# A selective-scan stage whose skip term, gate and C spread move to other engines

## The chip, the cores and the metric

One core of one Trainium2 chip runs the whole program. The metric is device time in microseconds (us) of one execution. The five engines run their own instruction lists in order and meet only at semaphores: TensorE (PE, with its weight loads as PEld), VectorE (DVE), ScalarE (ACT), GpSimd (POOL) and SyncE (SP), which here only issues transfers.

## The reference, cut to what matters

Two layers work on 4 images of 64x64 positions with 128 channels. The change is in the first mixer, which runs a Mamba block over each image twice (channels in two orders), 4096 steps each, with 256 inner channels d and 16 states n:

```python
u = silu(conv(x @ W_in[:256].T) + conv_b)        # 4 taps
x_dbl = u @ W_x.T                                # holds dt_low, B and C
dt = softplus(dt_low @ W_dt.T + b_dt)
h = exp(dt * A) * h + (dt * u) * B               # per step, per d and n
y = einsum('bdn,bn->bd', h, C) + u * D_skip
out = y * silu(z) @ W_out.T                      # z is the other half of x @ W_in
```

Everything after the mixer (a norm, an expert layer, a recurrent sweep over rows and columns, a spectral convolution) is the same in both programs.

## The kernel before, in words

`mamba_stage` works on tiles of 512 positions. A loop of 16 rounds (`PAIRS`) has four tiles (`q`) written out, so 64 tiles in all; a tile is called U and the one after it V. A tile has 32 groups n (`GROUPS`): group n holds four states and 32 channels, j = n // 8 says which four states (`QUADS`), k = n % 8 which 32 channels. Each engine's list is written out by hand as the body of one tile: a loop over n, with further work hung at chosen n. So "n = 10 on PE" is a place in PE's list, and another place in time than n = 10 on ACT.

For each group of U:

- PE turns four 128x128 blocks of the products dt*u*B into the bank `inject` (`make_inject`, L421; three banks, made two groups ahead).
- ACT makes `decay` = exp(dt*A) from `dt_rep` (`make_decay`, L595; six buffers, four groups ahead). L595 for n = 28 to 31 already serves V's first four groups, and can only start when scans 30 and 31 of U are over, since the buffers are the same.
- DVE scans: `scan`, L698, one TENSOR_TENSOR_SCAN.
- POOL keeps the last column as `carry` (`keep`, L792) and multiplies by C (`weigh`, L799, from `c_rep`).
- PE sums four such groups into `y_bank` (`add_up`, L431). A scan of group n = 0 waits for `add_up` of the sixth four of the tile before, because it overwrites that part of `h`.
- The products are made on DVE (`make_prod`, L689, two of 1024 elements for each j) and ACT (L587, eight of 256 for each j).

In between, the front of V is made: on PE the tap products, z, x_dbl, dt (`front_conv` L368, `front_z` L379, `front_x` L384, `front_dt` L391) into the two banks of `front` and the bank `misc`; on ACT `act_silu` (L531, four tiles, with a table load ahead and behind), `act_x` (L538, the copy of x_dbl), `act_b`, `act_dt`, `act_exp` and `act_ln` (L565); on DVE `correct` (L675); on POOL `steps_dt` (L786, L788), which ends dt. SP then stores dt to DRAM (L340) and loads it back repeated over partitions as `dt_rep` (L346, 32 transfers of 64 KB). `make_dtu` (L680), `turn_dtu` (L410) and `copy_dtu` (L577) bring dt*u to `dtu_t`, from which V's products are made.

C reaches `c_rep` by four matmuls with a selecting matrix (`spread_c`, L403) and four copies on ACT (`copy_c`, L570). `misc` is used seven times in a tile: z, B, and C and dt*u in turns.

The end of the tile before is made inside U: `end_y` (DVE, n = 5, L706) adds u*D to `y_bank`, `end_gate` (POOL, n = 5, L803) multiplies by the gate, `out_proj` (PE, n = 17, L440) projects, `end_skip` (DVE, L719) and `store` (POOL) bring it home. `act_silu` on ACT at n = 7 waits for both `end_y` and `end_gate`:

```python
act.wait_ge(y_ready, V + 1)
act.wait_ge(gated, V)
```

and `turn_b` on PE at n = 10 waits for `act_x`, which stands at n = 10 on ACT; PE's next turn of products stands behind it.

## Time and profile before

| | |
|---|---|
| median of 3 runs | 8301.86 us (8300.84 to 8304.58) |
| the profiled execution | 8299.05 us |
| its span in the trace | 8297.3 us |
| first and last scan of the mixer | 177.4 us and 4649.8 us |
| mean granted TensorE clock | 0.912 |
| busy over the span | PE 80%, DVE 66%, ACT 54%, POOL 48% |

The profile is one execution. Busy times leave out DMA issues and semaphore instructions. In a timeline row the number in brackets is how long the engine sat idle before the row, and the name behind it what ended that. The mixer is a little more than half of the time; the other half is not touched.

### The profile page before, as it was taken

To read this page: it belongs to the slowest core of one execution; us is meant where nothing else is said; L and a number is where in the kernel's file an instruction comes from. 1 tells how busy PE (TensorE), PEld (TensorE's weight loads), DVE (VectorE), ACT (ScalarE), POOL (GpSimd) and SP (SyncE) were. 2 spreads that over 40 slices of the span, in tenths; PEclk is the share of its full clock that TensorE was granted. 3 is DMA by queue.
4 is the path that set the end of the run, shared out by engine and by line. 5 is a ranking of instruction groups with operands and counts; after the bars stand their busy time and mean duration, and the time that the engine had idled before them with its cause. 6 is when DMAs were issued, how large, how long until landed. Compare 5 with 4: busy or idle time off the path is not lost. (4 is left out here: it accounts for less than half of the span.)

```text
span 8297.3 us, 162622 instructions
## 1 busy us (share of the span) xinstructions
PE 6667.1 (80%) x54862; PEld 4312.6 (52%) x54862; DVE 5439.8 (66%) x6202; ACT 4521.9 (54%) x7719; POOL 3952.9 (48%) x4328
## 2 busy tenths in 40 slices
PE   5777777777777777777777689899998568999996
PEld 2333333333333333333333344699996327888883
DVE  4888888888888888888888568411113246666664
ACT  3777777777777777777777411233333134444441
POOL 1888888888888888888888400000000000000000
PEclk8888888888888888888888899999999789999998
DMA  1111111111111111111111100000000342222226
GB/s 62 39 39 39 39 39 39 39 39 39 39 39 39 39 39 38 37 37 38 38 37 38 64 5 0 12 0 0 0 0 0 125 162 59 65 65 61 63 63 188
DMA packets 295487, 374.16 MB, mean 45 GB/s; under 512 B 60592, under 2 KB 190000, under 8 KB 290864
## 3 DMA queue, kind: packets, MB, share of 16 engines
q1 hardware_dynamic: 294992, 368.56, 15.0%
q8 instruction: 189, 3.10, 0.2%
q14 instruction: 306, 2.51, 0.1%
HBM read 256.18 MB, written 112.20 MB: 44 GB/s over the span
## 5 line engine op out<-in xcount | busy, mean ns | idle before, releaser
L698 DVE TENSOR_TENSOR_SCAN mamba_h<-mamba_decay,mamba_carry,mamba_inject 128x512 f32<-128x512 f32 x2048 | 2511.4, 1263 | 669.7 <-PE mamba_inject L421 436.6
L799 POOL TENSOR_TENSOR mamba_h<-mamba_h,mamba_c_rep 128x512 f32<-128x512 f32 x2048 | 2658.9, 1298 | 160.4
L421 PE MATMUL mamba_inject<-sb_ident,mamba_prod 128*128 128x128 f32 x8200 | 1424.7, 306 | 827.6 <-DVE mamba_h L698 755.2
L421 PEld LDWEIGHTS mamba_inject<-sb_ident,mamba_prod 128*128 128x128 f32 x8200 | 1039.9, 155 | 1881.9 <-DVE mamba_h L698 1227.1
L595 ACT ACTIVATE mamba_decay<-mamba_dt_rep,sb_a_log 128x512 f32<-128x512 f32 x2052 | 1438.1, 713 | 765.2 <-DVE mamba_h L698 763.7
L1159 PE MATMUL sweep_bank<-sweep_run,sb_sweep 128*128 128x128 f32 x9000 | 1007.9, 274 | 16.5 <-DVE sweep_run L1176 16.5
L1159 PEld LDWEIGHTS sweep_bank<-sweep_run,sb_sweep 128*128 128x128 f32 x9000 | 1007.1, 191 | 17.3 <-DVE sweep_run L1176 17.3
L792 POOL TENSOR_TENSOR mamba_carry<-mamba_h,mamba_zero 128x1 f32<-128x1 f32 x2048 | 818.1, 399 | 386.4 <-DVE mamba_h L698 384.9
L587 ACT ACTIVATE mamba_prod<-mamba_dtu_t,mamba_b_t 128x256 f32<-128x256 f32 x2056 | 966.6, 494 | 0.0
L689 DVE TENSOR_TENSOR mamba_prod<-mamba_dtu_t,mamba_b_t 128x1024 f32<-128x1024 f32 x514 | 948.3, 1845 | 3.7 <-ACT mamba_dtu_t L577 3.7
L1822 DVE COPY spectral_g<-spectral_g_bank 128x1024 f32<-128x1024 f32 x512 | 626.4, 1224 | 346.9 <-PE spectral_g_bank L1803 336.0
L1839 ACT ACTIVATE spectral_g<-spectral_g_bank 128x1024 f32<-128x1024 f32 x512 | 524.0, 1023 | 601.5 <-PE spectral_g_bank L1803 601.5
L1183 DVE TENSOR_TENSOR sweep_run<-sweep_part,wide 128x128 f32<-128x128 f32 x500 | 168.6, 337 | 842.4 <-ACT sweep_part L1195 842.4
L1803 PE MATMUL spectral_g_bank<-spectral_phi,m_stack 96*128 96x128 bf16 x8192 | 552.8, 220 | 54.2 <-DMA spectral_phi<-phi_hat 39.1
L431 PE MATMUL mamba_y_bank<-mamba_h,sb_sum_sel 128*32 128x512 f32 x4104 | 595.7, 656 | 0.0
L1766 PE MATMUL spectral_y_bank<-spectral_g,spectral_x 128*16 128x128 f32 x16640 | 554.4, 274 | 0.8 <-issue 0.7
L1803 PEld LDWEIGHTS spectral_g_bank<-spectral_phi,m_stack 96*128 96x128 bf16 x8192 | 459.6, 98 | 168.5 <-issue 141.1
L368 PE MATMUL mamba_front<-mamba_x_in,sb_conv_w 128*128 128x512 f32 x1056 | 505.0, 601 | 34.5 <-ACT mamba_x_in L520 34.5
L1766 PEld LDWEIGHTS spectral_y_bank<-spectral_g,spectral_x 128*16 128x16 f32 x16640 | 409.4, 96 | 70.6 <-issue 22.8
L1198 ACT ACTIVATE wide<-sweep_run 128x128 f32 x500 | 183.2, 366 | 347.3 <-DVE sweep_run L1183 347.3
L1195 ACT ACTIVATE sweep_part<-sweep_bank,sb_sweep_b 128x128 f32<-128x128 f32 x500 | 183.6, 367 | 315.3 <-PE sweep_bank L1159 315.3
L403 PE MATMUL mamba_misc<-mamba_x_dbl,sb_spread_c 128*128 128x512 f32 x518 | 290.7, 644 | 8.0 <-ACT mamba_c_rep L570 7.3
(255 smaller groups left out, 7372.8 us busy)
## 6 DMA issues: line engine op xcount, KB each, us to landing
mamba_dt_rep<-dt_kept SPq DMA_DIRECT2D x2080, 64.0 KB, 1.9
dt_kept<-mamba_dt SPq DMA_DIRECT2D x65, 512.0 KB, 2.8
y_within<-spectral_y SPq DMA_DIRECT2D x264, 64.0 KB, 1.9
spectral_y_t<-y_within SPq DMA_DIRECT2D x66, 256.0 KB, 3.8
yhat<-spectral_z SPq DMA_DIRECT2D x33, 512.0 KB, 2.8
uhat<-forward_out SPq DMA_DIRECT2D x8, 2048.0 KB, 7.7
spectral_a<-uhat SPq DMA_DIRECT2D x32, 512.0 KB, 4.5
inverse_rows<-yhat SPq DMA_DIRECT2D x8, 2048.0 KB, 10.9
```

The costliest lines, as they stand in the source:

```text
L421: mm = nc.tensor.transpose(inject[:, n % 3, C * t:C * (t + 1)], prod[:, j % 2, t, k].rearrange("p n c -> p (n c)"), consts["ident"][:])
L431: mm = nc.tensor.matmul(y_bank[32 * k:32 * (k + 1), half], w["sum_sel"][:], h[:, PARTS * (b % 3) + k], start=(j == 0), stop=(j == QUADS - ...
L587: nc.scalar.activation(prod[:, j % 2, t, :, part], dtu_by_32[:, t], ACT.Identity, scale=b_t[:, q % 2, t, n:n + 1]).then_inc(prod_act, 1)
L595: nc.scalar.activation(decay[:, n % DECAYS], dt_rep[:, k], ACT.Exp, scale=neg_a[:, n:n + 1]).then_inc(decayed, 1)
L689: nc.vector.tensor_tensor(prod[:, j % 2, :, :, part], dtu_by_32, factor, ALU.mult).then_inc(prod_dve, 1)
L698: nc.vector.tensor_tensor_scan(h[:, PARTS * (b % 3) + k], decay[:, n % DECAYS], inject[:, n % 3], carry[:, v, n:n + 1], ALU.mult, ALU.add) ...
L792: nc.gpsimd.tensor_tensor(carry[:, v, n:n + 1], h[:, PARTS * (n // PARTS % 3) + n % PARTS, NT - 1:NT], zero[:], ALU.add).then_inc(carried, 1)
L799: nc.gpsimd.tensor_tensor(h[:, at], h[:, at], c_rep[:, j], ALU.mult).then_inc(weighed, 1)
L1159: mm = nc.tensor.matmul(bank[:, g, 0:G * SIDE], w["sweep"][:, k, j], run[:, slot, g * G:(g + 1) * G, j:j + SIDE], start=(j == 0), stop=(j ...
L1766: mm = nc.tensor.matmul(y_bank[32 * tile:32 * tile + ROWS, c // 4 % 2, c % 4], x[:, f, first:first + ROWS], g[:, half, part, f], start=(pa ...
L1803: mm = nc.tensor.matmul(g_bank[:, c % 2, e], m_stack[:, h, BUILD * c + e], phi[:, h], start=True, stop=True)
L1822: copy(g[:, h, :, :, BUILD * c:BUILD * (c + 1)].rearrange("d r f e -> d (r f) e"), g_bank[:, c % 2].rearrange("d e r f -> d (r f) e")).the ...
```

## The change

- **u D.** `end_y` goes. Two matmuls with a diagonal matrix of D (`skip_u`, PE, n = 6 and 7) put u*D into `y_bank` as the first term, and `add_up` adds to it.
- **The gate.** `end_gate` is now on DVE at n = 4: two multiplications of `gate` by the bank. POOL has none.
- **C.** The four matmuls and four copies go. ACT's queue stores C (16x512) to DRAM (`keep_c`, n = 9) and loads it back in four transfers that repeat each of four rows over 32 partitions (`spread_c`, ACT n = 19, 21, 31, and 6 of the next tile). `act_x` waits until all four have landed, POOL's `weigh` for the one it reads.
- **dt.** The 32 loads of `dt_rep` become 8, each of 32 rows repeated four times. `steps_dt` is split: POOL's `subtract` (n = 14) does one of the two, from before the logarithm; `make_dt` on DVE (n = 19) adds the logarithm, which ACT now writes to `front`. `out_proj` therefore waits for `make_dt`.
- **Places.** Silu stands at n = 5 on ACT (was 7), its first two tiles wait for neither gate nor y; x_dbl at 9 (10). On PE z stands at 2 and 4 (5, 8), x_dbl at 6 (9), the two dt matmuls at 11 and 12 (both 10), `out_proj` at 18 (17), the order matmul at 19 (24), the taps at 25, 27, 29, 31 (25, 26, 28, 29). DVE's products are at n % 8 = 1 and 3 (0, 3).

The core of the diff, per function:

```diff
-COLUMNS = (("gamma", 0, 1), ("beta", 1, 1), ("conv_b", 2, 2), ("b_dt", 4, 2), ("d", 6, 2), ("s", 8, 2))
+CONV_AT = {25: (0, (0, 1)), 27: (0, (2, 3)), 29: (1, (0, 1)), 31: (1, (2, 3))}
+COLUMNS = (("gamma", 0, 1), ("beta", 1, 1), ("conv_b", 2, 2), ("b_dt", 4, 2), ("s", 6, 2))
...
-                    for part in range(PARTS):
-                        sp.dma_start(dt_rep[32 * part:32 * (part + 1), k],
-                                     dt_dram[32 * k:32 * (k + 1)]).then_inc(dt_loaded[k], 16)
+                    src = dt_dram[32 * k:32 * (k + 1)].unsqueeze(0).to_broadcast([PARTS, 32, NT])
+                    sp.dma_start(dt_rep[:, k], src).then_inc(dt_loaded[k], 16)
...
+            def skip_u(U, q, half):
+                if half == 0:
+                    pe.wait_ge(gated, U + 1)
+                nc.tensor.matmul(y_bank[:, half], w["d"][:, half], u[:, q % 2, half], start=True, stop=False,
+                                 skip_group_check=True).then_inc(skipped, 1)
...
             def out_proj(U, V):
                 pe.wait_ge(gated, U + 1)
                 pe.wait_ge(corrected, V + 1)
+                pe.wait_ge(dt_ready, V + 1)
...
             def act_silu(V, q, first=False):
                 if not first:
-                    act.wait_ge(y_ready, V + 1)
-                    act.wait_ge(gated, V)
+                    act.wait_ge(skipped, 2 * V - 1)
                 for k in range(4):
+                    if k == 2 and not first:
+                        act.wait_ge(gated, V)
...
             def act_x(V, first=False):
                 act.wait_ge(fronted, 8 * V + 6)
                 if not first:
-                    act.wait_ge(misc_made, MISC * V)
+                    act.wait_ge(c_stored, 16 * V)
+                    for j in range(QUADS):
+                        act.wait_ge(c_loaded[j], 16 * V)
...
+            def keep_c(V):
+                act.wait_ge(front_step, STEPS * V + 6)
+                nc.scalar.dma_start(c_dram, x_dbl[STATES:2 * STATES]).then_inc(c_stored, 16)
+
+            def spread_c(V, j):
+                act.wait_ge(weighed, GROUPS * V + BLOCKS_OF_32 * (j + 1))
+                act.wait_ge(c_stored, 16 * V + 16)
+                src = c_dram[PARTS * j:PARTS * (j + 1)].unsqueeze(1).to_broadcast([PARTS, 32, NT])
+                nc.scalar.dma_start(c_rep[:, j], src).then_inc(c_loaded[j], 16)
...
+            def make_dt(V):
+                dve.wait_ge(less, V + 1)
+                dve.wait_ge(front_step, STEPS * V + 13)
+                nc.vector.tensor_tensor(dt[:], dt[:], front[:], ALU.add).then_inc(dt_ready, 1)
...
+            def end_gate(U, q):
                 dve.wait_ge(summed, 8 * U + 3)
                 dve.wait_ge(out_ready, U + 2)
                 for half in range(2):
+                    e = nc.vector.tensor_tensor(y[:, half], gate[:, (q - 1) % 2, half], y_bank[:, half], ALU.mult)
+                e.then_inc(gated, 1)
...
+            def subtract(V):
+                pool.wait_ge(corrected, V + 1)
+                nc.gpsimd.tensor_tensor(dt[:], soft_pos[:], dt[:], ALU.subtract).then_inc(less, 1)
```

How the lists of instructions move, at three places. First ACT, around the silu of V: the last decays before it (n = 6 and 7 before, n = 4 and 5 now), then the first of its four tiles (`mamba_u`). Before:

```order
L595 ACTIVATE mamba_decay<-mamba_dt_rep,sb_a_log 128x512 [waits mamba_scanned]
L594 REGISTER_ALU
L595 ACTIVATE mamba_decay<-mamba_dt_rep,sb_a_log 128x512 [waits mamba_scanned]
L525 REGISTER_ALU
L526 REGISTER_ALU [waits mamba_y_ready]
L528 ISA [waits mamba_gated]
L531 ACT_TABLE_LOAD
L531 ACTIVATE mamba_u<-mamba_front,sb_columns 128x512 [waits mamba_fronted]
```

and now:

```order
L598 ACTIVATE mamba_decay<-mamba_dt_rep,sb_a_log 128x512 [waits mamba_scanned]
L590 ACTIVATE mamba_prod<-mamba_dtu_t,mamba_b_t 128x8x32
L520 ISA
L524 ISA [waits mamba_skipped]
L527 ACT_TABLE_LOAD
L527 ACTIVATE mamba_u<-mamba_front,sb_columns 128x512 [waits mamba_fronted]
L524 REGISTER_ALU
L527 ACTIVATE mamba_u<-mamba_front,sb_columns 128x512 [waits mamba_fronted]
L524 REGISTER_ALU [waits mamba_gated]
L527 ACTIVATE mamba_gate<-mamba_misc 128x512 [waits mamba_fronted]
```

The wait for the end of y is gone, and the one for the gate stands behind the two tiles of u.

Second PE, around the projection of the tile before (`mamba_front<-mamba_y`); `mamba_inject` is the turn of the products that the scans wait for. Before:

```order
L421 MATMUL mamba_inject<-sb_ident,mamba_prod 128x128 [waits mamba_scanned]
L421 MATMUL mamba_inject<-sb_ident,mamba_prod 128x128 x3
L440 MATMUL mamba_front<-mamba_y,sb_out_proj 128x512 [waits mamba_corrected,mamba_gated]
L441 MATMUL mamba_front<-mamba_y,sb_out_proj 128x512
L419 REGISTER_ALU
L421 MATMUL mamba_inject<-sb_ident,mamba_prod 128x128 [waits mamba_scanned]
```

and now:

```order
L441 REGISTER_ALU [waits mamba_gated]
L443 MATMUL mamba_front<-mamba_y,sb_out_proj 128x512 [waits mamba_dt_ready,mamba_corrected]
L444 MATMUL mamba_front<-mamba_y,sb_out_proj 128x512
L417 REGISTER_ALU
L419 MATMUL mamba_inject<-sb_ident,mamba_prod 128x128 [waits mamba_scanned]
L419 MATMUL mamba_inject<-sb_ident,mamba_prod 128x128 x3
L431 REGISTER_ALU
L433 MATMUL mamba_y_bank<-mamba_h,sb_sum_sel 32x512 [waits mamba_weighed]
L433 MATMUL mamba_y_bank<-mamba_h,sb_sum_sel 32x512 x3
L362 REGISTER_ALU
L363 ISA [waits mamba_skip_ready]
L363 MATMUL mamba_front<-wide,sb_order 128x512
```

The projection waits for the finished dt, and the order matmul, which waits for the skip behind the projection, stands one group later instead of seven.

Third SP, at the start of a tile's loads of `dt_rep`. Before:

```order
L340 DMA dt_kept<-mamba_dt 128x2x512 [waits mamba_dt_ready]
L341 ISA
L344 ISA [waits mamba_dt_stored]
L346 DMA mamba_dt_rep<-dt_kept 32x512 [waits mamba_decayed]
L346 DMA mamba_dt_rep<-dt_kept 32x512 x3
```

and now:

```order
L344 DMA dt_kept<-mamba_dt 128x2x512 [waits mamba_dt_ready]
L345 ISA
L348 ISA [waits mamba_dt_stored]
L350 DMA mamba_dt_rep<-dt_kept 128x1x512 [waits mamba_decayed]
L348 REGISTER_ALU
```

Four loads of 32 rows have become one into 128 partitions, eight times in a tile.

## Rows read from the trace of the kernel before

**Rows 1.** Busy time by engine, one tile of the mixer (start:end, length, engines, PEclk, DMA share, GB/s).

```profile
2066.60:2135.80 69.20, 51.62 (x245) 26.55 (x243) 57.30 (x48) 50.91 (x89) 61.01 (x67) 0.88 0.14 39
```

**Rows 2.** DVE's timeline in that tile (start, us, instruction, idle before and its releaser).

```profile
2066.59 1.28 DVE L698 TENSOR_TENSOR_SCAN mamba_h<-mamba_decay,mamba_carry,mamba_inject 128x512 f32<-128x512 f32 x1 [3.75 <-PE mamba_y_bank L431]
...
2068.90 3.61 DVE L698 TENSOR_TENSOR_SCAN mamba_h<-mamba_decay,mamba_carry,mamba_inject 128x512 f32<-128x512 f32 x3
2072.43 2.02 DVE L689 TENSOR_TENSOR mamba_prod<-mamba_dtu_t,mamba_b_t 128x1024 f32<-128x1024 f32 x1
...
2076.74 1.38 DVE L706 SCALAR_TENSOR_TENSOR mamba_y<-mamba_u,sb_columns,mamba_y_bank 128x512 f32<-128x512 f32 x2
...
2094.98 1.28 DVE L698 TENSOR_TENSOR_SCAN mamba_h<-mamba_decay,mamba_carry,mamba_inject 128x512 f32<-128x512 f32 x1 [4.61 <-PE mamba_inject L421]
...
2099.32 1.22 DVE L675 SCALAR_TENSOR_TENSOR mamba_dt<-mamba_dtu,mamba_front 128x1024 f32<-128x1024 f32 x1 [0.30 <-ACT mamba_dtu L561]
...
2111.40 1.23 DVE L680 TENSOR_TENSOR mamba_dtu<-mamba_dt,mamba_u 128x1024 f32<-128x1024 f32 x1 [2.25 <-POOL mamba_dt L788]
...
2130.78 1.28 DVE L698 TENSOR_TENSOR_SCAN mamba_h<-mamba_decay,mamba_carry,mamba_inject 128x512 f32<-128x512 f32 x1 [0.88 <-PE mamba_inject L421]
...
2135.80 1.28 DVE L698 TENSOR_TENSOR_SCAN mamba_h<-mamba_decay,mamba_carry,mamba_inject 128x512 f32<-128x512 f32 x1 [3.57 <-PE mamba_y_bank L431]
```

**Rows 3.** POOL's timeline in that tile.

```profile
2078.80 2.35 POOL L803 TENSOR_TENSOR mamba_y<-mamba_y,mamba_gate 128x1024 f32<-128x1024 f32 x1
...
2105.70 2.38 POOL L786 TENSOR_TENSOR mamba_soft_pos<-mamba_soft_pos,mamba_dtu 128x1024 f32<-128x1024 f32 x1
2108.15 3.21 POOL L788 TENSOR_TENSOR mamba_dt<-mamba_soft_pos,mamba_dt 128x1024 f32<-128x1024 f32 x1
```

**Rows 4.** ACT's timeline in that tile.

```profile
2072.65 0.58 ACT L570 ACTIVATE mamba_c_rep<-mamba_misc 128x512 f32<-128x512 f32 x1
...
2081.30 1.28 ACT L531 ACT_TABLE_LOAD   x1 [3.72 <-POOL mamba_y L803]
```

**Rows 5.** PE's timeline in that tile.

```profile
2080.41 1.94 PE L431 MATMUL mamba_y_bank<-mamba_h,sb_sum_sel 128*32 128x512 f32 x8
...
2090.57 1.11 PE L397 MATMUL mamba_misc<-sb_ident,mamba_x_dbl 128*128 128x128 f32 x4 [3.43 <-ACT mamba_x_dbl L538]
2091.48 3.03 PE L391 MATMUL mamba_front<-mamba_x_dbl,sb_dt_proj 128*128 128x512 f32 x4
...
2102.28 1.02 PE L440 MATMUL mamba_front<-mamba_y,sb_out_proj 128*128 128x512 f32 x2
...
2113.87 1.11 PE L421 MATMUL mamba_inject<-sb_ident,mamba_prod 128*128 128x128 f32 x4 [5.46 <-DVE mamba_h L698]
```

**Rows 6.** Busy time and clock of one stretch after PE's longest idle time.

```profile
2112.00:2114.00 2.00, 0.13 (x1) 0.13 (x2) 2.00 (x3) 0.18 (x2) 1.92 (x3) 0.50 0.72 266
```

**Rows 7.** SP's queue in that tile (start, us, issue).

```profile
2111.39 0.38 SPq L340 DMA_DIRECT2D dt_kept<-mamba_dt  x1
2114.72 15.77 SPq L346 DMA_DIRECT2D mamba_dt_rep<-dt_kept  x32
```

**Rows 8.** DMA issues (KB each, median us from issue to landing).

```profile
mamba_dt_rep<-dt_kept SPq DMA_DIRECT2D x2080, 64.0 KB, 1.9
...
matrices_raw<-in_m_all SPq DMA_DIRECT2D x8, 1024.0 KB, 4.8
...
sb_spread_c<-in_spread_c SPq DMA_DIRECT2D x1, 256.0 KB, 2.8
```

**Rows 9.** DMA share of 16 engines and GB/s, last two columns, in four stretches of transfers.

```profile
4.00:24.00 20.00, 0.00 (x0) 0.00 (x0) 0.00 (x0) 0.00 (x0) 0.00 (x0) 1.00 1.00 419
...
159.00:160.00 1.00, 0.68 (x4) 0.71 (x4) 0.17 (x1) 0.00 (x0) 0.00 (x0) 0.50 1.02 385
...
161.00:176.00 15.00, 13.35 (x23) 5.60 (x24) 2.51 (x3) 10.49 (x20) 0.00 (x0) 0.63 0.50 135
...
6588.00:6606.00 18.00, 7.08 (x32) 6.89 (x32) 2.48 (x2) 0.00 (x0) 0.00 (x0) 0.50 1.04 358
```

More of the change, by code:

```diff
@@ L313, in mamba_stage @@
         summed = s.sem("summed")
-        y_ready = s.sem("y_ready")
         gated = s.sem("gated")
+        c_stored = s.sem("c_stored")
+        c_loaded = [s.sem(f"c_loaded{j}") for j in range(QUADS)]
+        less = s.sem("less")
+        skipped = s.sem("skipped")
         out_ready = s.sem("out_ready")
@@ L386, in front_x, with front_dt @@
                                  stop=True).then_inc(fronted, 1)
-            def front_dt(V):
+            def front_dt(V, half):
                 pe.wait_ge(front_step, STEPS * V + 6)
-                for half in range(2):
-                    nc.tensor.matmul(front[:, half], w["dt"][:, half * C:(half + 1) * C], x_dbl[:],
-                                     start=True, stop=True).then_inc(fronted, 1)
+                nc.tensor.matmul(front[:, half], w["dt"][:, half * C:(half + 1) * C], x_dbl[:],
+                                 start=True, stop=True).then_inc(fronted, 1)
             def turn_b(V):
@@ L399, in turn_b @@
                 mm.then_inc(misc_made, 1)
-            def spread_c(V, j):
-                pe.wait_ge(misc_read, MISC * V + C_AT[j] + 1)
-                nc.tensor.matmul(misc[:], w["spread_c"][:, j], x_dbl[:], start=True, stop=True).then_inc(misc_made, 1)
             def turn_dtu(V, half):
@@ L456, in _ @@
             turn_b(0)
-            front_dt(0)
-            spread_c(0, 0)
-            spread_c(0, 1)
+            for half in range(2):
+                front_dt(0, half)
             for half in range(2):
                 turn_dtu(0, half)
-            spread_c(0, 2)
             front_order(0, 1, 1)
@@ L606, in _ @@
             act_ln(0)
-            copy_c(0, 0)
-            copy_c(0, 1)
+            keep_c(0)
+            for j in range(QUADS - 1):
+                spread_c(0, j)
             for half in range(2):
                 copy_dtu(0, half, first=True)
-            copy_c(0, 2)
             act_order(1, 1)
@@ L644, in _ @@
                             act_ln(V)
-                            copy_c(V, 0)
-                        if n == 20:
-                            copy_c(V, 1)
-                        if n in (22, 23):
-                            copy_dtu(V, n - 22)
-                        if n == 25:
+                        if n == 23:
                             act_order(4 * i + (q + 2), wq)
-                        if n == 28:
-                            copy_c(V, 2)
+            for j in range(QUADS):
+                act.wait_ge(c_loaded[j], 16 * (4 * PAIRS + (j < QUADS - 1)))
         @block.vector
@@ L705, in end_y @@
                 for half in range(2):
-                    e = nc.vector.scalar_tensor_tensor(out=y[:, half], in0=u[:, (q - 1) % 2, half],
-                                                       scalar=w["d"][:, half:half + 1], in1=y_bank[:, half],
-                                                       op0=ALU.mult, op1=ALU.add)
-                e.then_inc(y_ready, 1)
+                    e = nc.vector.tensor_tensor(y[:, half], gate[:, (q - 1) % 2, half], y_bank[:, half], ALU.mult)
+                e.then_inc(gated, 1)
             def end_skip(i, U, q):
@@ L746, in _ @@
             correct(0, first=True)
+            make_dt(0)
             make_dtu(0, 0)
@@ L811, in _ @@
             pool.wait_ge(zeroed, 1)
-            steps_dt(0)
+            subtract(0)
             with loop(mybir.EngineType.Pool) as i:
@@ L818, in _ @@
                         weigh(U, n)
-                        if n == 5:
-                            end_gate(U, q)
-                        if n == 17:
-                            steps_dt(V)
-                        if n == 21 and q % 2 == 0:
+                        if n == 14:
+                            subtract(V)
+                        if n == 30 and q % 2 == 0:
                             store(i, U, q)
             U = 4 * PAIRS
-            end_gate(U, 0)
             store(PAIRS, U, 0)
@@ L1996, in metaformer @@
             with ExitStack() as inner:
-                names = ["order", "in", "x_proj", "dt_proj", "out_proj", "sum_sel", "spread_c", "mask", "columns",
+                names = ["order", "in", "x_proj", "dt_proj", "out_proj", "sum_sel", "skip_d", "mask", "columns",
                          "a_log", "conv_w"]
@@ L2082 @@
     sum_sel = np.tile(np.eye(32, dtype=np.float32), (PARTS, 1))
-    spread_c = np.zeros((C, QUADS, PARTS, 32), np.float32)
-    for n in range(STATES):
-        spread_c[STATES + n, n // PARTS, n % PARTS] = 1
+    skip_d = np.zeros((C, 2, C), np.float32)
+    for c in range(INNER):
+        skip_d[c % C, c // C, c % C] = m["D_skip"][c]
     pick = np.zeros((C, EXPERTS, C), ml_dtypes.bfloat16)
```

114 lines of the change are left out of this document (52 added, 62 removed).

## The prediction

> **What bounds the kernel now.** I read the views in this order: busy time of one tile, then DVE's timeline for what it waits for, then the lists of ACT, PE and POOL for why, then the transfers.
>
> A tile of the mixer takes 69.20 us; no engine is full: POOL is busy for 61.01 us, DVE 57.30, PE 51.62, ACT 50.91 [rows 1]. So the tile is set by a ring of waits that closes through the scans, and DVE's gaps are the place to count. They are 69.20 - 57.30 = 11.9 us [rows 1, 2]: 4.61 before scan 13, 2.25 before dt*u, 0.88 before scan 31, 3.57 before scan 0 of the next tile, and some 0.6 in gaps of 0.30.
>
> - The 4.61 us: ACT stands idle for 3.72 us until POOL's gate product (2.35 us) is over, and only then loads the table for silu [rows 3, 4]. x_dbl is late by that, PE stands 3.43 us for it, then runs its transposes and the two dt matmuls in 1.11 and 3.03 us, and the products for scan 13 stand behind them [rows 5].
> - The 2.25 us: dt is finished by two POOL instructions, 2.38 and 3.21 us [rows 3].
> - The 0.88 us: the tap matmuls of n = 28 and 29 stand close together on PE.
> - The 3.57 us: scan 31, decay, last product of ACT, turn, sums, scan 0. It is a chain of instructions and buffers that the change leaves alone.
>
> **The change, part by part.** All in us per tile, 64 tiles; the sum is made against the profiled execution (8299.05), which is 2.8 below the median.
>
> *DVE's own work.* u*D with the bank took 1.38 for two halves [rows 2]; the gate product has the same sizes and the bank as one operand: same price, 0. `make_dt` is new, 1024 elements with the bank as an operand, as `correct` (1.22, [rows 2]): **+1.2**. Products keep their number and, with POOL mostly busy beside them, their 2.0.
>
> *Gaps removed.* Silu waits for neither gate nor y, and the gate is done on DVE at n = 4. POOL's long pair is one instruction (2.4), started by `correct` two groups ahead of `make_dt`. The taps are spread out. 4.61 + 2.25 + 0.88 + 0.6 = **-8.3**. POOL loses the gate and one sum, 2.35 + 2.4, and idles at n = 14 until `correct`; from there it has 13 groups, at (61.01 - 2.35 - 2.38 - 3.21) / 32 = 1.66 each [rows 1, 3], 21.6, until the sums that scan 0 waits for. DVE takes some 26 from the end of `subtract` (35 after scan 0) to that place: hidden, 0. Were that cover gone, each us of POOL would be one of the tile. PE loses four matmuls and gains two: slack, 0. ACT loses four copies of 0.58 [rows 4] and gains five DMA issues, of 0.38 as the store's to 15.77 / 32 = 0.49 as the loads' [rows 7]: between -0.4 and +0.2, 0. The first list entry behind silu is now the C load for j = 3; x_dbl waits for its landing.
>
> *A new wait on PE.* `out_proj` waits for `make_dt`, and behind it stand the turns for scans 21 and 22 and the order matmul, which waits for DVE's skip. PE will idle some 7 us there. After its 5.46 us of idle time in the trace the granted clock is 0.50 (1.2 instead of 2.4 GHz), and a turn takes 1.11 [rows 5, 6]. `out_proj` is two matmuls of 1.02, overlapping, 1.9 in all at the high level; the two dt matmuls of the same size took 3.03 on a clock that had just been low [rows 5]. I take 3.4. DVE has dt*u and scan 20 to do meanwhile (2.4), so scan 21 is late by 1.4, scan 22 (turn, sums, order matmul ahead) by 1.2. With 0.3 at scan 9, behind u*D and x_dbl: **+2.9** (0 to 4).
>
> Up to here: 69.2 + 1.2 - 8.3 + 2.9 = 65.0.
>
> *The loads.* This is the term that decides. Walking DVE with 1.18 per scan (3.61 for three, less an overlap of 0.1), 2.0 per product [rows 2], and 1.2 for the one beside an idle POOL, `make_dt` is over at 38 after scan 0: 20 scans 23.6, six products 11.0, gate 1.3, `correct` 1.1, `make_dt` 1.1. The store and its wait take 3.3 (2111.39 to 2114.72, [rows 7]). Then eight loads of `dt_rep` follow, with two C loads issued at about 40 and 43 and a third at 64, in front of the next tile. The last decay that reads a fresh `dt_rep` is at n = 3 of the next tile on ACT, wanted at 68; silu stands two groups behind it.
>
> A load now writes 256 KB, and no row shows one that repeats rows. Bounds: spread over 16 engines, 16 KB each, as the C matrix (256 KB, 2.8 to landing), with some 0.7 of engine time; spread over four, 64 KB each, as the 1024 KB load, 4.8 to landing [rows 8]. The source has four pieces as its outermost count in every one of these loads (four rows of C, four repeats of dt), where all the loads of the trace have 32 or more; I take the split in four. It speaks against the change: the transfers stand in line on the same four engines.
>
> The Trainium skill ("DMA: Bandwidth & Descriptors", section "Why a DMA increments its semaphore by 16 and not by 1") says that a transfer is divided over the largest number of engines, up to 16, that divides the outermost count of both sides, and that these are the lowest-numbered ones. By that rule it is four, always the same; the sum without it would be the 65.0 above. No transfer of the trace has a count under 16 to show it.
>
> Engine time of a load of 64 KB: at 385 GB/s and a share of 1.02 (2 KB rows, stored) an engine moves 23.6 GB/s, 2.8 us; at 358 and 1.04 (1.5 KB rows, loaded) 21.5, 3.05; at 419 and 1.00, 2.5; in the small loads of dt, 135 at 0.50, 16.9, 3.9 [rows 9]. I take 2.9. Eleven of them, from about 41.2, and 0.7 to land: the last `dt_rep` is there at 73.8, 5 to 6 late. Silu then starts 4.3 later than without; the z matmul and the turn for scan 7 stand behind its first tile. Of the 4.3, 1.6 is slack: scan 7 is late by **+2.7**. x_dbl waits for the C load behind that, but dt's chain on ACT has room (it waits for `correct` today). 65.0 + 2.7 = 67.7, which is 1.5 below 69.2, and 64 x 1.5 = 96: 8299 - 96 = 8203, with the median's offset 8206. Forecast **8205**.
>
> **Rivals.**
>
> - *The loads use 16 engines.* Then 12 loads of 0.7 engine time are nothing, and 65.0 stands: 64 x 4.2 = 269, **8035**. For it: every load of the trace runs so. Against: none of them repeats rows.
> - *The loads land too late (slower).* Place: ACT at n = 0 to 3, waiting for the last `dt_rep`, silu behind it, PE's turn for scan 7 behind that. Each 0.1 us more on a load costs 1.1 on a tile. It decides from 3.04 us per load on, where 67.7 has become 69.2. For it: 1.5 KB rows were at 3.05, the small loads at 3.9. At 3.2 it is 3.3 more, 71.0, 64 x 1.8 = 115: **8415**. At 3.9 it is 11 more, near 8900. Against: the small loads have two packets per engine, a long queue hides their start.
> - *Another wait takes up the rest.* ACT stands at the logarithm for `correct` (DVE n = 17), and at x_dbl for a C load of 4.8, and PE's clock may be low at the tile's end: four sums there took 1.94 at the low level once [rows 5], and each such doubling costs about 1. 1.5 of these and nothing is gained: **8300**.
> - *The change doesn't do what it says.* The list of ACT shows silu ahead of the wait for the gate, and the list of SP eight loads. What it may fail to do is shorten: a C load is issued from ACT's own queue, and a long issue (one of these could take far more than 0.5) would hold the decays. Each 1 us more per issue is up to 5 us of ACT's time, of which some 3 is covered; this goes with the third.
>
> **How the numbers follow.** The forecast gets 0.42: most of it faster, but it stands 1.5 us a tile from the line. Sixteen engines 0.20. Late loads 0.27. The others 0.11, half of it faster. A measurement can tell 0.2%, about 17 us, from no change. Faster: 0.36 + 0.20 + 0.05 = 0.61. Slower: 0.02 + 0.27 + 0.03 = 0.32. Same: 0.07. The range reaches from just under the sixteen-engine case, 8020, to the late loads at 3.2 us, 8430; what is left out is a load at 3.3 us or more. The forecast's own range, with 2.8 to 3.05 per load, is 8120 to 8310.
>
> **What would show it.** Right: no idle time of ACT before silu's table load on POOL or DVE, but idle time before L598 that ends with `dt_rep`; the landing of `dt_rep` at 5 us or more and growing through a tile, with a DMA share near 0.25 of 16 engines; a PE gap before `out_proj` of 6 us or more and a half clock behind it; a tile of about 67.7 with DVE busy for 58.5. Wrong: landing times near 2.8 (then the tile is 65 or less), or a tile above 69, with ACT waiting for more than 3 us for a load, or DVE waiting for a C load through POOL. If the boundary gap of 3.6 grows, the clock or the loads reach the tile's end, which I took for unchanged.

## The result, and the profile after

The changed kernel takes **8099.2 us** (median of 4 runs, 8093.7 to 8106.6) against 8302.3 before: a ratio of 0.9756, 95% interval 0.9739 to 0.9773. It is 203 us faster; the forecast was 97. The direction and the range held, the size was off by a factor of two. Two of the seven runs of the kernel before that stand beside the first four experiments (the loads on sixteen and on two engines, the place of the products, the logarithm in SBUF) took 8186 and 8191 us at a mean granted clock of 0.96 instead of 0.91, which is why the ratios of those four are known to 1% only.

All of it is in the mixer. The first view is the scan's own line in the profile after (min/median/max ns, first and last start). The second and third are the busy time of 2000 us in the middle of the mixer, before and after (start:end, length, PE, PEld, DVE, ACT, POOL, PEclk, DMA share, GB/s):

```profile
L707 DVE TENSOR_TENSOR_SCAN mamba_h<-mamba_decay,mamba_carry,mamba_inject x2048: 1244/1256/1282, 171.5 to 4438.2; 128x512 f32<-128x512 f32 x187
```

```profile
1000.00:3000.00 2000.00, 1493.27 (x7027) 778.50 (x7026) 1637.65 (x1331) 1454.33 (x2513) 1762.88 (x1934) 0.88 0.14 39
```

```profile
1000.00:3000.00 2000.00, 1462.09 (x7296) 749.37 (x7295) 1667.57 (x1429) 1474.79 (x2528) 1694.60 (x1970) 0.88 0.15 57
```

From the first to the last scan it was 4472.4 us and is 4266.7: 206 us less over 64 tiles, 69.9 and 66.7 a tile. In 2000 us there are 28.6 tiles before and 30.0 after, so DVE was busy for 57.3 us of a tile and idle for 12.7, and is now busy for 55.6 and idle for 11.1. In this account of DVE's time half of the gain is work that became cheaper, which I had not counted; the gaps shrank by 1.6 us only, not by the 2.7 of the forecast.

The work first. The page's group of DVE's products (count, busy, mean ns) before and after:

```profile
L689 DVE TENSOR_TENSOR mamba_prod<-mamba_dtu_t,mamba_b_t 128x1024 f32<-128x1024 f32 x514 | 948.3, 1845 | 3.7 <-ACT mamba_dtu_t L577 3.7
```

```profile
L698 DVE TENSOR_TENSOR mamba_prod<-mamba_dtu_t,mamba_b_t 128x1024 f32<-128x1024 f32 x514 | 746.8, 1453 | 3.7 <-ACT mamba_dtu_t L580 3.7
```

The same eight products of a tile, 1.845 us each, take 1.453: 3.1 us a tile.

Now the gaps. DVE's timeline over one tile after, as in [rows 2] for before. This tile takes 69.96 us, more than the mean of 66.7:

```profile
2043.76 2.45 DVE L707 TENSOR_TENSOR_SCAN mamba_h<-mamba_decay,mamba_carry,mamba_inject 128x512 f32<-128x512 f32 x2 [2.54 <-PE mamba_y_bank L433]
...
2060.63 2.45 DVE L707 TENSOR_TENSOR_SCAN mamba_h<-mamba_decay,mamba_carry,mamba_inject 128x512 f32<-128x512 f32 x2 [3.67 <-PE mamba_inject L419]
2065.77 1.28 DVE L707 TENSOR_TENSOR_SCAN mamba_h<-mamba_decay,mamba_carry,mamba_inject 128x512 f32<-128x512 f32 x1 [2.69 <-PE mamba_inject L419]
...
2079.16 1.19 DVE L698 TENSOR_TENSOR mamba_prod<-mamba_dtu_t,mamba_b_t 128x1024 f32<-128x1024 f32 x1
2080.28 1.21 DVE L679 SCALAR_TENSOR_TENSOR mamba_dt<-mamba_dtu,mamba_front 128x1024 f32<-128x1024 f32 x1
...
2084.96 1.20 DVE L685 TENSOR_TENSOR mamba_dt<-mamba_dt,mamba_front 128x1024 f32<-128x1024 f32 x1
...
2090.10 0.75 DVE L725 SCALAR_TENSOR_TENSOR mamba_skip<-mamba_x_in,sb_columns,mamba_front 128x512 f32<-128x512 f32 x1 [1.39 <-PE mamba_front L444]
...
2093.58 4.79 DVE L707 TENSOR_TENSOR_SCAN mamba_h<-mamba_decay,mamba_carry,mamba_inject 128x512 f32<-128x512 f32 x4 [1.35 <-POOL mamba_carry L799]
...
2113.72 2.45 DVE L707 TENSOR_TENSOR_SCAN mamba_h<-mamba_decay,mamba_carry,mamba_inject 128x512 f32<-128x512 f32 x2 [3.33 <-PE mamba_y_bank L433]
```

The gap before scan 13, the one before dt*u and the one before scan 31 are gone. `correct` (L679) and `make_dt` (L685) run without a wait. The two gaps behind `out_proj` are there as forecast, 1.39 before the skip (and so before scan 21) and 1.35 before scan 22, and so is the gap at the tile's end, 2.54 and 3.33 here and 3.6 in the mean. New are 3.67 before scan 7 and 2.69 before scan 9. ACT and PE show why. ACT's timeline, from the decay it makes at n = 1:

```profile
2043.89 0.72 ACT L598 ACTIVATE mamba_decay<-mamba_dt_rep,sb_a_log 128x512 f32<-128x512 f32 x1 [0.42 <-DMA mamba_dt_rep<-dt_kept]
...
2047.79 0.72 ACT L598 ACTIVATE mamba_decay<-mamba_dt_rep,sb_a_log 128x512 f32<-128x512 f32 x1 [2.38 <-DMA mamba_dt_rep<-dt_kept]
...
2052.07 0.72 ACT L598 ACTIVATE mamba_decay<-mamba_dt_rep,sb_a_log 128x512 f32<-128x512 f32 x1 [3.16 <-DMA mamba_dt_rep<-dt_kept]
...
2055.63 1.28 ACT L527 ACT_TABLE_LOAD   x1
```

and PE's, behind it:

```profile
2057.66 2.08 PE L382 MATMUL mamba_front<-mamba_x_in,sb_in 128*128 128x512 f32 x2 [6.32 <-ACT mamba_u L527]
2059.53 1.91 PE L419 MATMUL mamba_inject<-sb_ident,mamba_prod 128*128 128x128 f32 x8
2061.24 1.92 PE L426 MATMUL mamba_y_bank<-mamba_u,sb_skip_d 128*128 128x512 f32 x2
```

with the granted clock (the third number from the end) in that stretch:

```profile
2058.00:2062.00 4.00, 4.00 (x11) 2.44 (x11) 1.37 (x2) 2.87 (x5) 0.91 (x2) 0.50 0.03 11
```

The last three parts of `dt_rep` come 3.9 and 4.3 us apart, the last one 8.3 us after scan 0 (2052.07 against 2043.76); no wait for the gate stands ahead of silu's table load any more, but silu is 11.9 us into the tile. PE waits 6.32 us for its first tile and then works at half pace, on a granted clock of 0.50: 2.08 and 1.92 for matmuls that took 1.02 in [rows 5]. That holds scan 9 as well.

The transfers, on SP's queue and ACT's:

```profile
2018.53 0.36 SPq L344 DMA_DIRECT2D dt_kept<-mamba_dt  x1
2021.60 15.79 SPq L350 DMA_DIRECT2D mamba_dt_rep<-dt_kept  x8
```

```profile
2018.88 0.54 ACTq L569 DMA_DIRECT2D mamba_c_rep<-c_kept  x1
2019.82 0.52 ACTq L569 DMA_DIRECT2D mamba_c_rep<-c_kept  x1
2040.49 0.54 ACTq L569 DMA_DIRECT2D mamba_c_rep<-c_kept  x1
```

Eight loads take SP's list as long as 32 did [rows 7], but not because each issue is slow. SP waits before each for the decay that frees its buffer, and six of the eight issues here took 0.51 to 0.84 us; only the last two were held up, 2.20 and 2.57, together:

```profile
2032.57 4.82 SPq L350 DMA_DIRECT2D mamba_dt_rep<-dt_kept  x2
```

From about 1 us behind the first C load's issue (2019.9) to 0.7 before the last landing (2051.4) are 31.5 us, for eleven loads: 2.9 us each, as taken in the forecast from rows of other transfers. The last two `dt_rep` are 3.9 and 4.3 apart and not 2.9, probably since the third C load (issued at 2040.49) is under way beside them.

How many engines carry these loads is in the last two columns of a stretch in which they run (share of the 16 DMA engines, GB/s):

```profile
2024.00:2036.00 12.00, 11.38 (x70) 6.52 (x67) 10.82 (x10) 7.54 (x14) 11.45 (x15) 1.00 0.27 100
```

Four busy engines of 16 would be 0.25. The share of 0.27 is that and a little other traffic, and it stays there while C's and dt's loads are both under way: 0.28 and 104 GB/s from 2020 to 2051.4. This is the sign that the forecast had asked for ("near 0.25").

### The profile page after: what moved, and what is told of

It reads as the page before. It is cut to its first block and busy times, and to the rows that moved or that the text cites. A ratio compares the mean times of both kernels' runs of the same rounds, so it can differ in the third digit from the quotient of the medians.

```text
span 8093.5 us, 160157 instructions
## 1 busy us (share of the span) xinstructions
PE 6431.0 (79%) x54583; PEld 4164.7 (51%) x54600; DVE 5326.3 (66%) x6267; ACT 4396.5 (54%) x7460; POOL 3612.4 (45%) x4198
## 5 line engine op out<-in xcount | busy, mean ns | idle before, releaser
L419 PEld LDWEIGHTS mamba_inject<-sb_ident,mamba_prod 128*128 128x128 f32 x8200 | 974.9, 148 | 1158.2 <-issue 587.4
L419 PE MATMUL mamba_inject<-sb_ident,mamba_prod 128*128 128x128 f32 x8200 | 1266.0, 289 | 363.3 <-DVE mamba_h L707 194.5
L799 POOL TENSOR_TENSOR mamba_carry<-mamba_h,mamba_zero 128x1 f32<-128x1 f32 x2048 | 852.5, 416 | 299.2 <-DVE mamba_h L707 299.0
L698 DVE TENSOR_TENSOR mamba_prod<-mamba_dtu_t,mamba_b_t 128x1024 f32<-128x1024 f32 x514 | 746.8, 1453 | 3.7 <-ACT mamba_dtu_t L580 3.7
L433 PE MATMUL mamba_y_bank<-mamba_h,sb_sum_sel 128*32 128x512 f32 x4104 | 574.8, 633 | 6.2 <-POOL mamba_h L807 6.2
L371 PE MATMUL mamba_front<-mamba_x_in,sb_conv_w 128*128 128x512 f32 x1056 | 537.9, 634 | 1.8 <-ACT mamba_x_in L515 1.8
L443 PE MATMUL mamba_front<-mamba_y,sb_out_proj 128*128 128x512 f32 x130 | 132.0, 1119 | 410.4 <-DVE mamba_dt L685 409.0
L382 PE MATMUL mamba_front<-mamba_x_in,sb_in 128*128 128x512 f32 x130 | 128.5, 1090 | 384.2 <-ACT mamba_u L527 384.2
```

What stands on the lines that cost most here:

```text
L419: mm = nc.tensor.transpose(inject[:, n % 3, C * t:C * (t + 1)], prod[:, j % 2, t, k].rearrange("p n c -> p (n c)"), consts["ident"][:])
L433: mm = nc.tensor.matmul(y_bank[32 * k:32 * (k + 1), half], w["sum_sel"][:], h[:, PARTS * (b % 3) + k], start=False, stop=(j == QUADS - 1), ...
L698: nc.vector.tensor_tensor(prod[:, j % 2, :, :, part], dtu_by_32, factor, ALU.mult).then_inc(prod_dve, 1)
L799: nc.gpsimd.tensor_tensor(carry[:, v, n:n + 1], h[:, PARTS * (n // PARTS % 3) + n % PARTS, NT - 1:NT], zero[:], ALU.add).then_inc(carried, 1)
```

## The experiments

All are the changed kernel or the one before with the edit named; times are medians, ratios are to the kernel before on the same chip, which took 8299 to 8302 us on each.

### The loads of dt_rep on sixteen engines

```diff
-                    src = dt_dram[32 * k:32 * (k + 1)].unsqueeze(0).to_broadcast([PARTS, 32, NT])
-                    sp.dma_start(dt_rep[:, k], src).then_inc(dt_loaded[k], 16)
+                    for part in range(PARTS):
+                        sp.dma_start(dt_rep[32 * part:32 * (part + 1), k],
+                                     dt_dram[32 * k:32 * (k + 1)]).then_inc(dt_loaded[k], 16)
```

(and the two waits count by 64.)

> The changed kernel, with each load of dt_rep issued as four loads of 32 rows again (as before the change); the four C loads stay as they are. Theory A (a load whose source has an outermost count of four runs on four engines, and they stand in line): the landing comes back to about 2 us, ACT's waits for dt_rep (349 us in all in the changed kernel) go to nearly nothing, silu starts earlier, and DVE's gaps behind scans 6 to 8 (3.7 and 2.7 us in many tiles) go: about 3 to 4 us a tile, 64 tiles, so 7870 to 7910 us. Rival B (the loads are on all engines and the issue queue is what makes them late): 32 issues at 0.49 us take the same 15.8 us as the eight do now, so the time stays at 8100 within 20 us.

Measured: **7874.1 us**, ratio 0.953 (0.944 to 0.962). ACT's waits for `dt_rep` over the whole run (us, times), in the changed kernel and here:

```profile
  DMA mamba_dt_rep<-dt_kept: 349.4, 161
```

```profile
  DMA mamba_dt_rep<-dt_kept: 5.1, 6
DMA to landing us min/median/max: 1.7/2.2/6.4
```

161 waits of together 349 us have become 6 of 5 us, and 225 us of the time are gone, 3.5 a tile. The list of SP still needs 16 us for its issues, so rival B falls. DVE's waits for the turns from 1000 to 3000 us, in the changed kernel and here:

```profile
DVE mamba_h L707 <- PE mamba_inject L419: 181.9, 87, 4.2
```

```profile
DVE mamba_h L708 <- PE mamba_inject L420: 78.6, 64, 2.0
```

With 30.0 and 31.7 tiles in the 2000 us that is 6.1 and 2.5 a tile. The gap before scan 7, 3.2 in the mean, is gone; of the one before scan 9, 1.75 in the mean, 1.2 stays though the loads are on time.

### The same with two engines

```diff
-                    src = dt_dram[32 * k:32 * (k + 1)].unsqueeze(0).to_broadcast([PARTS, 32, NT])
-                    sp.dma_start(dt_rep[:, k], src).then_inc(dt_loaded[k], 16)
+                    for part in range(2):
+                        src = dt_dram[32 * k:32 * (k + 1)].unsqueeze(0).to_broadcast([2, 32, NT])
+                        sp.dma_start(dt_rep[64 * part:64 * (part + 1), k], src).then_inc(dt_loaded[k], 16)
```

(and the two waits count by 32.)

> The changed kernel, with each load of dt_rep split in two, each for 64 partitions with an outermost count of two in the source. Theory A (that count sets the number of engines): each half runs on two engines, which then carry all of the 2 MB of a tile, 1 MB each at 23 GB/s, some 46 us behind the store, instead of 23; the last dt_rep lands 20 us or more later, of which at most 5 are covered: 9000 us or more. Rival B (all sixteen engines carry it, only the issue counts): sixteen issues instead of eight, still under 16 us, and the time stays at 8100 within 20 us.

Measured: **9447.0 us**, ratio 1.144 (1.133 to 1.155). The longest waits from 1000 to 3000 us (in total, times, longest):

```profile
PE mamba_front L383 <- ACT mamba_u L528: 605.9, 23, 27.3
ACT mamba_decay L599 <- DMA mamba_dt_rep<-dt_kept: 576.5, 134, 6.3
```

PE stands up to 27 us for silu's first tile, which stands behind the loads. The same bytes with the outermost count at 32, 4 and 2 give 7874, 8099 and 9447. A smaller count costs; the bytes and the number of issues do not explain it (32, 8 and 16 issues). The engines' share does. A stretch of loads here (count 2) and in the kernel with a count of 32:

```profile
2085.00:2115.00 30.00, 22.66 (x119) 11.42 (x117) 22.82 (x19) 11.62 (x21) 26.83 (x33) 0.94 0.15 56
```

```profile
2047.00:2063.00 16.00, 14.99 (x83) 7.71 (x81) 13.28 (x11) 8.49 (x16) 15.29 (x19) 0.91 0.55 154
```

0.15 of 16 engines at 56 GB/s with a count of 2, 0.27 at 100 with a count of 4, 0.55 at 154 with 32, where the issues set the pace and not the engines. Theory A holds.

### C stored four times, its loads with a count of 16

```diff
-                nc.scalar.dma_start(c_dram, x_dbl[STATES:2 * STATES]).then_inc(c_stored, 16)
+                nc.scalar.dma_start(c_dram.rearrange("n (r t) -> n r t", r=4),
+                                    x_dbl[STATES:2 * STATES].unsqueeze(1).to_broadcast([STATES, 4, NT])
+                                    ).then_inc(c_stored, 16)
...
-                src = c_dram[PARTS * j:PARTS * (j + 1)].unsqueeze(1).to_broadcast([PARTS, 32, NT])
+                src = c_dram[PARTS * j:PARTS * (j + 1)].rearrange("n (r t) -> (n r) t", r=4)
+                src = src.unsqueeze(1).to_broadcast([4 * PARTS, 8, NT])
```

(and C's place in DRAM is four times as long.) `dt_rep` stays at a count of four.

> The changed kernel with C stored four times and its loads with an outermost count of 16; the loads of dt_rep stay at four. Theory A (all loads with a count of four stand in line on the same engines): two C loads of 2.9 us leave the line ahead of dt_rep and one from its end, so the last dt_rep lands 5.8 to 8.7 us earlier, more than the 6 it is late by: 7880 to 7920 us, nearly all of what sixteen engines for dt_rep gave. Rival M (the C loads go over ACT's queue and other engines, and never were in the way): 8100 within 20 us.

Measured: **7867.4 us**, ratio 0.948 (0.946 to 0.950). SP's issues of `dt_rep` (min/median/max ns), in the changed kernel and here, and ACT's waits here:

```profile
L350 SPq DMA_DIRECT2D mamba_dt_rep<-dt_kept x520: 507/632/4497, 162.9 to 4434.2; - x174
```

```profile
L350 SPq DMA_DIRECT2D mamba_dt_rep<-dt_kept x520: 507/510/2551, 159.6 to 4211.2; - x174
...
  DMA mamba_dt_rep<-dt_kept: 34.2, 33
```

With `dt_rep` untouched the waits for it fall from 349 to 34 us. The C loads, on another issue queue, were in its line: rival M falls, and theory A holds (the time is 13 us below its range). Both edits together:

> dt_rep in four loads of 32 rows, and C stored four times in DRAM, so that each C load's source has an outermost count of 16 (16 rows, each repeated 8 times). Theory A: the three C loads no longer hold four engines for 9 us of a tile; what is left of late loads goes: ACT reads the first dt_rep of a tile a little earlier, 7840 to 7874 us, at best 0.5 us a tile. Rival: the C loads cost nothing once dt_rep is on sixteen engines, 7874 within 8 us.

Measured: **7869.3 us** (7863.6 to 7871.7), against 7874.1 (7869.8 to 7875.7) without the one for C: 5 us, hardly apart, and inside both forecasts. Either cure does.

### The loads of the change in the kernel before

```diff
-                    for part in range(PARTS):
-                        sp.dma_start(dt_rep[32 * part:32 * (part + 1), k],
-                                     dt_dram[32 * k:32 * (k + 1)]).then_inc(dt_loaded[k], 16)
+                    src = dt_dram[32 * k:32 * (k + 1)].unsqueeze(0).to_broadcast([PARTS, 32, NT])
+                    sp.dma_start(dt_rep[:, k], src).then_inc(dt_loaded[k], 16)
```

> The kernel before, with the 32 loads of dt_rep in a tile replaced by the eight of the change (outermost count four), nothing else. Theory A: the loads need 8 x 2.9 = 23 us instead of 16 behind the store, the first lands at 5 us instead of 2. The store of dt starts 45 us into the tile of 70 here, the last load lands at 72.5, 2.5 us into the next tile, where it is wanted at about 3: no C loads stand in between. So little is lost, 0 to 1.5 us a tile, 8300 to 8400 us. That is the change's one part that costs something, and it costs it only together with the C loads. Rival B: no effect, 8300 within 10.

Measured: **8299.4 us**, ratio 1.0001 (0.9991 to 1.0011). Nothing is lost, as rival B has it. The loads with a count of four cost 225 us where the C loads stand in their line. Without them they cost nothing, in the kernel before as here, and in the changed one with C spread as above.

### The place of DVE's products

In the changed kernel back to n % 8 = 0 and 3:

```diff
-                        if n % 8 in (1, 3):
+                        if n % 8 in (0, 3):
```

> The changed kernel, with DVE's two products of each j back at n % 8 = 0 and 3 (1 and 3 in the change). Theory C (the place of the products against POOL's multiplications made them cheaper, 1.45 us a product instead of 1.85): the mean product goes back to 1.8 or more, 8 x 0.4 = 3 us a tile, and the time to 8200 to 8300 us. Rival D (POOL has less work and trails the scans less, which makes the products cheap wherever they stand): the mean stays at 1.45 and the time within 30 us of 8100.

Measured: **8052.6 us**, ratio 0.9745 (0.965 to 0.984), with a mean product of 1.565. Neither: the products cost 0.11 more each, and the kernel is 47 us *faster*. ACT's waits for `dt_rep` fell from 349 us to:

```profile
  DMA mamba_dt_rep<-dt_kept: 155.0, 57
```

With the loads of `dt_rep` repaired:

> dt_rep in four loads of 32 rows, and DVE's products at n % 8 = 0 and 3. In the changed kernel that place was worth 47 us. Theory I (it was worth that because a product less stands ahead of correct, dt is ready 1.2 us earlier and so are the late loads): with loads that are on time it is worth nothing, 7874 to 7930 us. Rival J (the place is better by itself): 7820 to 7835 us.

Measured: **7987.9 us** (7980.2 to 8000.2), 114 us *slower* than with the products at 1 and 3, with 1.648 instead of 1.530 a product. Both readings miss: with loads on time the place 0 and 3 costs more than theory I allowed, and rival J had the sign wrong. Of the 114 us the dearer products would be 60 (8 x 0.118 x 64); where the rest comes from stays open. That 0 and 3 gained while the loads were late fits their waits, which more than halved; that dt was ready earlier for want of one product ahead of it is my reading. In the kernel before, the other way round:

```diff
-                        if n % 8 in (0, 3):
+                        if n % 8 in (1, 3):
```

> The kernel before, with DVE's two products of each j at n % 8 = 1 and 3 (as in the change). With the products at 0 and 3 the changed kernel had them at 1.57 us on average against 1.45 and was 50 us faster all the same; so the place is worth about 0.1 us a product, and the rest of the fall from 1.85 is POOL's. Theory D: the mean product of this kernel is still above 1.7, and the time within 30 us of 8300. Theory C (place alone): 1.5 or less and 150 to 200 us less.

Measured: **8282.1 us**, ratio 0.998 (0.997 to 0.9989), with 1.682 a product instead of 1.845: theory D's time holds, its mean of over 1.7 just misses. Of the 0.39 that a product lost in the change the place is 0.11 to 0.16; the rest comes with the other parts of the change. And in the kernel before cheaper products, 83 us less of DVE's work in all (8 x 0.163 x 64), are worth only 18 us, since the gaps grow in their stead. So the 3.1 us a tile that they lost in the change are no proof of as much gain.

What a product costs can be read from POOL's timeline beside it. In the kernel before, next to the product of [rows 2] that starts at 2072.43 and takes 2.02:

```profile
2072.09 1.28 POOL L799 TENSOR_TENSOR mamba_h<-mamba_h,mamba_c_rep 128x512 f32<-128x512 f32 x1
2073.33 1.17 POOL L792 TENSOR_TENSOR mamba_carry<-mamba_h,mamba_zero 128x1 f32<-128x1 f32 x1
```

and in the changed kernel a product that finds POOL idle, with POOL's next instruction:

```profile
2066.97 1.20 DVE L698 TENSOR_TENSOR mamba_prod<-mamba_dtu_t,mamba_b_t 128x1024 f32<-128x1024 f32 x1
```

```profile
2067.13 1.09 POOL L799 TENSOR_TENSOR mamba_carry<-mamba_h,mamba_zero 128x1 f32<-128x1 f32 x1 [2.10 <-DVE mamba_h L707]
```

POOL's multiplication ends 0.94 us after the first product's start, and the product lasts 1.08 us more. POOL's copy of one column, which takes 0.19 us by itself, comes due meanwhile, takes 1.17 and ends with the product. The second product takes 1.20, and it is the copy that is held. The same holds for every product from 1000 to 3000 us. Before, 71 of 230 took 1.2 us; each of the other 159 lasted for what was left of POOL's running instruction and 1.07 to 1.09 more, 2.14 in the mean. In the change 113 of 243 took 1.2, and the other 130, by the same sum, 1.68 in the mean. So a product's price is the part of POOL's instruction that it meets. Its own place and POOL's list both act through that; how the rest of the 0.39 is divided between POOL's lighter list and the new order of the other instructions no run shows.

### The logarithm in SBUF, the projection not waiting for dt

```diff
-                nc.scalar.activation(front[:], dtu[:], ACT.Ln).then_inc(front_step, 1)
+                nc.scalar.activation(dtu[:], dtu[:], ACT.Ln).then_inc(front_step, 1)
...
-                nc.vector.tensor_tensor(dt[:], dt[:], front[:], ALU.add).then_inc(dt_ready, 1)
+                nc.vector.tensor_tensor(dt[:], dt[:], dtu[:], ALU.add).then_inc(dt_ready, 1)
...
-                pe.wait_ge(dt_ready, V + 1)
```

> The changed kernel, with the logarithm written to SBUF (dtu) instead of the bank front, so that the projection need not wait for the finished dt; its wait for dt_ready is gone because the bank is no longer read there. Theory E (my +2.9 us a tile: PE's idle time of 6.4 us before the projection, a low clock behind it, and late turns for scans 21 and 22): the idle time and both gaps of DVE (1.5 and 1.2 us) go, 2 to 2.7 us a tile, less what a sum of two SBUF tiles costs DVE and POOL (up to 0.8): 7960 to 8050 us. Rival F (the tile is set by the loads and silu, and the gaps only move): 8100 within 20 us.

Measured: **8160.2 us**, ratio 0.988 (0.978 to 0.997), 61 us slower than the change, outside both forecasts. With the loads repaired:

> Both edits: dt_rep in four loads of 32 rows, and the logarithm in SBUF with the projection not waiting for dt. With the loads out of the way (7874 us), theory E says that the wait of PE before the projection now costs what its gaps on DVE show, 1.5 + 1.9 us a tile, 7660 to 7780 us; rival F2 (PE then stands at the sums of the fourth four, which wait for POOL, and POOL is held up by two sums of SBUF tiles on DVE): nothing is gained, 7860 to 7960 us.

Measured: **7915.8 us**, 42 us slower than 7874.1. PE's waits there, 1000 to 3000 us, against the one that was removed, in the kernel with the loads repaired:

```profile
PE mamba_y_bank L434 <- POOL mamba_h L807: 114.5, 40, 4.6
...
PE mamba_front L443 <- DVE mamba_dt L679: 53.9, 31, 2.0
```

```profile
PE mamba_front L444 <- DVE mamba_dt L686: 205.1, 32, 6.7
```

6.4 us of idle time a tile went, 3.6 came back as a wait for POOL's weighing, which the sums one group later need, and 1.7 as the projection's wait for `correct`. The wait of PE for dt would cost what it shows on DVE only if nothing else were as late; theory E falls, and F2 holds in its time and in what PE waits for. That the two sums on DVE are what holds POOL up is not shown.

### Silu's wait for the gate in front of its first tile

In the kernel with the loads of `dt_rep` repaired:

```diff
                     act.wait_ge(skipped, 2 * V - 1)
+                    act.wait_ge(gated, V)
                 for k in range(4):
-                    if k == 2 and not first:
-                        act.wait_ge(gated, V)
```

> dt_rep in four loads of 32 rows, with silu's wait for the gate back in front of its first tile (the change has it in front of the third). The gate is done on DVE at n = 4. Theory K (most of the removed gaps come from the gate leaving POOL, not from the place of the wait): silu starts up to 1.5 us later, of which scan 7's turn has 1 to 2 us of slack: 7874 to 7950. Rival L (the split wait is what freed ACT): 2 to 3 us a tile, 8000 us or more.

Measured: **8034.3 us** (8030.4 to 8057.2), 160 us slower than 7874.1, 2.5 a tile. ACT, PE and DVE, 1000 to 3000 us:

```profile
PE mamba_front L383 <- ACT mamba_u L527: 162.1, 30, 5.5
...
DVE mamba_h L707 <- PE mamba_inject L420: 159.9, 91, 2.8
...
ACT L527 <- DVE mamba_y L714: 87.6, 30, 3.0
```

K falls, L holds. ACT stands 2.9 us a tile for the gate, and DVE's waits for the turns are twice the 78.6 us without it. The place of this one wait is worth 2.5 us a tile, though the gate had already left POOL.

### POOL's store in the kernel before

```diff
-                        if n == 21 and q % 2 == 0:
+                        if n == 30 and q % 2 == 0:
                             store(i, U, q)
```

> The kernel before, with POOL's store of every second tile at n = 30 instead of 21 (as in the change). In the kernel before the tiles take 69.22 and 70.72 us in turns, and my sum began from one of 69.20. Theory G (the 1.5 us of every second tile are this store, 1.2 to 1.5 us of POOL in front of the sums that the next scans wait for): all tiles take 69.2 and 32 x 1.5 = 48 us go: 8255. Rival H (it comes from elsewhere, or from POOL's total, which stays the same): 8300 within 10 us.

Measured: **8302.5 us**, ratio 1.0004 (0.9995 to 1.0014). H: the store is not what makes every second tile 1.5 us longer. What is, is seen in part: in the tile from 1996 to 2066 of the trace before, the two dt matmuls take 3.62 us instead of the 3.03 in [rows 5], on a clock that is low all the while:

```profile
2020.67 3.62 PE L391 MATMUL mamba_front<-mamba_x_dbl,sb_dt_proj 128*128 128x512 f32 x4
...
2022.00:2024.00 2.00, 2.00 (x3) 0.56 (x2) 0.00 (x0) 1.58 (x4) 0.85 (x1) 0.50 0.00 0
```

and the gap before scan 13 is 5.52 instead of 4.61. That is 0.9 of the 1.5; the rest stays open.

## Why the prediction had the sign and missed the size

- **Gaps removed, -8.3.** Right: the gaps before scan 13, dt*u and scan 31 are gone, and putting the gate's wait back costs 160 us, 2.5 a tile. The other parts (u*D on PE, C over the DMA, the split of `steps_dt`, the places on PE) no run tried apart, so what each gave is argued from the trace before.
- **The new wait on PE, +2.9.** Of the right size in the trace (6.4 us of idle time, a low clock, 1.4 and 1.35 on DVE). As a price it was wrong: without this wait (and with the logarithm in SBUF, which that takes) the kernel is slower, not 2.7 us a tile faster, as PE then waits for POOL's weighing and for `correct`. Why it is slower and not the same stays open.
- **The loads.** Shown: the count of four in the source makes them late, all of them stand in one line, at 2.9 us each. This is the one thing that spoke against the change, and it took 225 to 232 us of the gain. Mis-sized was what it costs: I had the last landing 6.1 us into the next tile and +2.7; in the tile shown, a long one, it is at 8.3, and the gaps before scans 7 and 9 are 6.4. DVE's waits for the turns over 30 tiles are 181.9 us, 6.1 a tile, of which 1.2 are those behind `out_proj`: 4.9, against 3.0 forecast (2.7 and the 0.3 at scan 9). Scan 7 is 3.2 of them and scan 9 1.7. I had let the turns behind silu run at the high clock, though PE had stood 6 us for it. Most of scan 9's part is not the loads' doing, as 1.2 of it stays with the loads on time.
- **DVE's own work, +1.2.** This step failed most: the sum has nothing for the products. `make_dt` came as forecast (1.21), but I wrote that the products "keep their number and, with POOL mostly busy beside them, their 2.0". They fell from 1.845 to 1.453 us, -3.1 us a tile. DVE was to be busy for 58.5 and is for 55.6. The words "mostly busy beside them" were the error: what counts is how much of POOL's instruction is left when a product starts, and two products of that very tile (at 2067.78 and 2101.65) had taken 1.20 before the change. In the change 47% of the products meet none of it, before 31%.
- **The start of the sum.** I took one tile of 69.20 for the mean. Every second tile takes 70.7, the mean is 69.9: 0.7 us a tile, 45 us of the 106 that are missing. In the mean tile DVE's gaps were 12.7 and not 11.9, and with the tile's end left at 3.6 there were 9.1 to remove and not 8.3. The waits over many tiles would have shown it.

Together, from 67.7: -2.9 for DVE's work, +1.9 for gaps, gives 66.7, as measured; from 69.9 instead of 69.2 that is 3.2 a tile, instead of 1.5, and 203 us instead of 97. This adds up DVE's busy and idle time; it does not say what cheaper products alone would gain, and in the kernel before they gained little (18 us of 83). Of the rivals, sixteen engines was priced at 8035; with the loads repaired the kernel takes 7874, as the same two errors stood in that price.

A version that beats both kernels is the change with either cure: 7867 to 7874 us, 0.948 to 0.953 of the kernel before.

The rule of the Trainium skill ("DMA: Bandwidth & Descriptors", "Why a DMA increments its semaphore by 16 and not by 1") would have the loads on the lowest-numbered four engines. The runs agree: a count of 32, 4 and 2 at the same bytes gives 7874, 8099 and 9447 us, the share of the 16 engines is 0.27 with a count of 4 and 0.15 with 2, and loads of two different issue queues stand in one line. The engines' numbers themselves no view here shows.

## What to carry to other kernels

When a load repeats rows, look at the outermost count of its source as the instruction carries it, not at its bytes: merging four loads into one saved issues that cost nothing, and quartered the engines that carry it. Such a load was harmless alone and costly beside another of its kind, so try the parts of a change together and apart. A product of two SBUF tiles on DVE costs what it meets of POOL's list, so look at POOL's timeline beside it before pricing it. And take the base of a sum from many periods, and a wait's price from what is late next, not from its length.

## What the runs showed of the hardware

- Loads whose source has an outermost count of 4 ran at a share of 0.27 of the 16 DMA engines and 100 GB/s, those with a count of 2 at 0.15 and 56, and loads issued by SP and by ACT shared these engines (0.28 and 104 GB/s with both under way).
- An issue of such a load was held up while earlier ones were under way: on SP it took 507 ns at least and up to 4497, with a median of 632 in the change and 510 when the C loads were spread; of the eight of one tile the last two took 2.20 and 2.57 us, the others 0.51 to 0.84. On ACT's list an issue of this form took 514 ns at least, 526 in the median.
- A VectorE product of two SBUF tiles (1024 elements) waited for the GpSimd instruction that was running, and then took 1.07 to 1.10 us; it took 1.2 when none was running, and a GpSimd instruction that came due meanwhile waited for it (a copy of one column 1.1 to 1.2 us instead of 0.19). By place and by what GpSimd had to do, the mean was 1.43 to 1.87 us for the same work.
